# Two layer norms applied tile by tile on ScalarE, in place of GpSimd sweeps and a VectorE product

**Profile.** How to read it: one execution, slowest core, us unless ns; L and a number is a source line. 1 busy time by engine, 2 the same in 40 slices (tenths; PEclk the granted TensorE clock), 3 DMA queues, 4 the chain that set the end, 5 groups by cost and what they waited for, 6 DMA issues and landing times.

```text
span 721.3 us, 11672 instructions
## 1 busy us (share of the span) xinstructions
PE 668.0 (93%) x3796; PEld 578.9 (80%) x3796; DVE 519.4 (72%) x1256; ACT 344.3 (48%) x731; POOL 80.0 (11%) x64
## 2 busy tenths in 40 slices
PE   7988999799999999999999999999999989989975
PEld 6768888688898889888988789888988878867434
DVE  5877675777488767876687768866787478688675
ACT  4436346443553545444544454354535454522825
POOL 1030021021102030113002300211020002010000
PEclk8999999899999999999999999999999999999997
DMA  8730000000000100000000100010000000002308
GB/s 313 198 92 1 1 1 1 0 1 1 1 1 0 59 1 1 1 30 31 0 0 0 58 0 0 0 58 0 2 1 1 0 2 1 1 0 101 133 1 233
DMA packets 25562, 23.95 MB, mean 33 GB/s; under 512 B 2224, under 2 KB 19504, under 8 KB 25520
## 3 DMA queue, kind: packets, MB, share of 16 engines
q1 hardware_dynamic: 23360, 22.81, 9.6%
q10 hardware_dynamic: 2160, 0.61, 0.4%
HBM read 15.03 MB, written 8.39 MB: 32 GB/s over the span
## 4 chain that ended last, share of the span: by engine, by line
PE 55%; DVE 26%; issue 10%; ACT 6%; DMA 1%; POOL 1%; DVEq 0%; POOLq 0%; ACTq 0%; SPq 0%
PE bank L991 9%; PE bank L992 9%; PE bank L928 9%; PE bank L930 8%; PE bank L929 8%; PE bank L996 7%; DVE rec L708 3%; ACT cell_tanh L484 3%; PE bank L956 3%; DVE cell L697 2%; DVE rec_hi L604 2%; DVE cell L694 2%; DVE state_hi L604 2%; ACT gate L479 2%; DVE cand L692 1%
## 5 line engine op out<-in xcount | busy, mean ns | idle before, releaser
L479 ACT ACTIVATE gate<-bank,bias 128x258 f32<-128x258 f32 (+1 forms) x392 | 171.6, 505 | 185.6 <-PE bank L930 184.9
L928 PE MATMUL bank<-state_hi,wih_hi 128*128 128x258 f32 (+1 forms) x392 | 123.0, 314 | 15.4 <-DVE state_lo L606 10.0
L930 PE MATMUL bank<-state_hi,wih_lo 128*128 128x258 f32 (+1 forms) x392 | 118.2, 302 | 0.0
L929 PE MATMUL bank<-state_lo,wih_hi 128*128 128x258 f32 (+1 forms) x392 | 118.0, 301 | 0.0
L991 PE MATMUL bank<-adj_hi,y_hi 128*128 128x512 f32 x256 | 101.5, 397 | 0.5 <-DVE y_hi L604 0.4
L992 PE MATMUL bank<-adj_lo,y_hi 128*128 128x512 f32 x256 | 101.0, 394 | 0.0
L708 DVE TENSOR_TENSOR rec<-gate,cell_tanh 128x258 f32<-128x258 f32 (+1 forms) x104 | 56.3, 541 | 55.5 <-ACT cell_tanh L484 55.5
L484 ACT ACTIVATE cell_tanh<-cell 128x258 f32<-128x258 f32 (+1 forms) x112 | 50.5, 451 | 93.7 <-DVE cell L697 64.5
L928 PEld LDWEIGHTS bank<-state_hi,wih_hi 128*128 128x128 f32 x392 | 74.4, 190 | 24.6 <-DVE state_lo L606 10.3
L929 PEld LDWEIGHTS bank<-state_lo,wih_hi 128*128 128x128 f32 x392 | 74.6, 190 | 2.9 <-issue 0.2
L930 PEld LDWEIGHTS bank<-state_hi,wih_lo 128*128 128x128 f32 x392 | 74.5, 190 | 0.0
(11 more groups left out here) (156 smaller groups left out, 1202.3 us busy)
## 6 DMA issues: line engine op xcount, KB each, us to landing
hidden_scratch<-hb SPq DMA_DIRECT2D x16, 256.0 KB, 2.0
hidden<-hidden_scratch SPq DMA_DIRECT2D x4, 1024.0 KB, 9.0
out_dram<-xa SPq DMA_DIRECT2D x16, 256.0 KB, 2.9
xa<-adj_t_dram SPq DMA_DIRECT2D x7, 512.0 KB, 9.1
xa<-x_dram SPq DMA_DIRECT2D x7, 512.0 KB, 7.3
xa<-x_dram SPq DMA_DIRECT2D x2, 256.0 KB, 5.0
h<-adj_t_dram SPq DMA_DIRECT2D x1, 512.0 KB, 11.5
whh_first_stage<-whh_t_dram SPq DMA_DIRECT2D x2, 256.0 KB, 11.3
```

The source lines that it names most:

```text
L479: act.activation(gate[:, q, st.own], gate_ps[q][:, 0:n], ACT.Tanh if q == CELL else ACT.Sigmoid, bias=bias[:, (st.p - 1) * GATES + q:(st.p ...
L928: pe.matmul(bank, a_hi, b_hi, start=first, stop=False)
L929: pe.matmul(bank, a_hi, b_lo, start=False, stop=False)
L930: return pe.matmul(bank, a_lo, b_hi, start=False, stop=last)
```

**Timings so far.**

| what | value |
|---|---|
| median of three runs | 722.6 us |
| the profiled execution | 723.1 us, span 721.3 us |
| TensorE (PE) busy | 668.0 us, 93% |
| VectorE (DVE) busy | 519.4 us, 72% |
| ScalarE (ACT) busy | 344.3 us, 48% |
| GpSimd (POOL) busy | 80.0 us, 11% |
| GpSimd's centring of 128 x 1024, L349 | median 1.91 us, 14 times |
| GpSimd's product of 128 x 1024, L356 | median 1.97 us, 7 times |
| GpSimd's power for 8 values a partition, L410 | median 1.91 us, 15 times |
| VectorE's ReLU and product, L750 | median 1.22 us, 9 times |
| a steady period (302.28 to 379.60 for the same matmul) | 77.3 us |

**Reference program.**

```python
h = relu(layernorm(x))                     # first norm, over the 128 features
h = relu(adj @ (h @ Wg0 + bg0))            # two graph convolutions
h = relu(adj @ (h @ Wg1 + bg1))
for p in 1, 2, 3, 4:                       # LSTM over windows of p positions
    h[last position of each window] = lstm_last(Wih[p-1], Whh[p-1], windows(h, p))
x = x + h
h = relu(layernorm(x))                     # second norm
A_norm = adj + I                           # dinv = 1/sqrt(deg)
agg = (A_norm * dinv[:, None] * dinv[None, :]) @ h
x = x + batchnorm(relu(batchnorm(agg @ W1.T + b1)) @ W2.T + b2)
```

**Patch.** ScalarE applies each norm as `Relu(x * rstd - mean * rstd)`, one instruction for each of the eight tiles, with scale and shift per partition; for the second norm the factor is `rstd * dinv`. GpSimd now makes only the small factors and shifts. The eight tiles are run in two groups of four: for the second norm at the ends of k = 5 and 6, for the first at the ends of k = 12 and 13. VectorE takes the second norm's moments at k = 4 where it was k = 6. Graph 0's first norm stays on VectorE, and so does the second norm of the last graph.

```diff
-            def layernorm(g, which):
-                normalise_head(pool, g, which)
-                root(g, which)
-                if which == 0:
-                    normalise_tail(pool, g)
+            def scales(g, which):
+
+                moments_plus_eps(pool, g, which)
+                wait_past(pool, ln_done if which == 0 else f_scaled, g.count(1, 0))
+                root(g, which)
+                pool.wait_ge(ln_rstd[which], g.count(1, 1))
+                factor = rstd[:, 0, :]
+                if which == 1:
+                    factor = scale[:, :]
+                    pool.tensor_tensor(factor, rstd[:, 1, :], dinv[:, :], ALU.mult).then_inc(ln_scaled, 1)
+                    pool.wait_ge(ln_scaled, g.count(1, 1))
+                pool.tensor_tensor(shift[:, which, :], moments[:, which, :, 0], factor, ALU.mult).then_inc(ln_product[which], 1)
+                pool.wait_ge(ln_product[which], g.count(1, 0 if which == 0 else 1))
+                pool.tensor_tensor(shift[:, which, :], shift[:, which, :], minus_one[:, :], ALU.mult).then_inc(ln_shift[which], 1)
...
+            def normalised(g, which, tiles):
+                if 0 in tiles:
+                    act.wait_ge(ln_shift[which], g.count(1, 1))
...
+                for n in tiles:
+                    factor = rstd[:, 0, n:n + 1] if which == 0 else scale[:, n:n + 1]
+                    ins = act.activation(norm[:, n, :], xa[:, g.index, n, :], ACT.Relu, scale=factor,
+                                         bias=shift[:, which, n:n + 1])
+                if NT - 1 in tiles:
+                    ins.then_inc(ln_done if which == 0 else f_scaled, 1)
...
+                    if k in (5, 6) and ended is not None and lstm is not None:
+                        normalised(ended, 1, FIRST_TILES if k == 5 else LAST_TILES)
...
+                    if k in (12, 13) and coming is not None:
+                        normalised(coming, 0, FIRST_TILES if k == 12 else LAST_TILES)
...
             def features(g, tiles, part):
 
-                n = tiles.stop - tiles.start
-                dve.wait_ge(ln_rstd[1], g.count(1, part))
-                dve.tensor_tensor(scale[:, tiles], rstd[:, 1, tiles], dinv[:, tiles], ALU.mult).then_inc(ln_scaled, 1)
-                dve.wait_ge(ln_scaled, g.count(1, part))
-                dve.wait_ge(ln_centred[1], g.count(1, part))
-                dve.scalar_tensor_tensor(out=norm[:, tiles, :], in0=norm[:, tiles, :], scalar=0.0,
-                                         in1=scale[:, tiles].unsqueeze(2).broadcast_to([P, n, D]),
-                                         op0=ALU.max, op1=ALU.mult).then_inc(f_scaled, 1)
+                if is_last(g):
...
                 dve.wait_ge(f_scaled, g.count(1, part))
...
-                    if k == 6 and ended is not None and not alone:
+                    if k == 4 and ended is not None and not alone:
                         ln_moments_of(ended, 1)
```

More of the change, by code:

```diff
@@ L59, in kept @@
         return [r for r in self.runs if all(r % q != e for q, e in later)]
-FIRST_CONSTS, CONSTS, CONSTS_SET = 3, 15, 5
+FIRST_CONSTS, CONSTS, CONSTS_SET = 3, 15, 6
 EARLY_TILES = 4
@@ L220, in program @@
         minus_half = place("minus_half", [P, NT])
+        minus_one = place("minus_one", [P, NT])
+        shift = place("shift", [P, 2, NT])
         eps = place("eps", [P, NT])
@@ L284, in program @@
             sem("deg_step"), sem("rowsum_ps"), sem("dinv_diag"), sem("dinv_ps"), sem("dinv_ready"))
-        ln_stats, ln_moments, ln_veps, ln_rstd, ln_centred = (
+        ln_stats, ln_moments, ln_veps, ln_rstd, ln_product, ln_shift = (
             [sem(f"{name}{which}") for which in range(2)]
-            for name in ("ln_stats", "ln_moments", "ln_veps", "ln_rstd", "ln_centred"))
+            for name in ("ln_stats", "ln_moments", "ln_veps", "ln_rstd", "ln_product", "ln_shift"))
+        last_centred_set = sem("last_centred_set")
         ln_done = sem("ln_done")
@@ L333, in periods, with moments_plus_eps @@
                 one(j)
-        def normalise_head(eng, g, which):
+        def moments_plus_eps(eng, g, which):
             eng.wait_ge(ln_moments[which], g.count(1, 1))
             eng.tensor_tensor(veps[:, which, :], moments[:, which, :, 1], eps[:, :], ALU.add).then_inc(ln_veps[which], 1)
-            wait_past(eng, f_t_ps, g.count(NC, -2 * NC if which == 0 else 0))
-            if which == 0:
[L343 to L356, removed]
         block = ctx.enter_context(nc.Block())
@@ L402, in _ @@
             pool.memset(minus_half[:, :], -0.5).then_inc(consts_set, 1)
+            pool.memset(minus_one[:, :], -1.0).then_inc(consts_set, 1)
             pool.memset(eps[:, :], EPS).then_inc(consts_set, 1)
@@ L431, in stage @@
                     else:
-                        layernorm(ended, 1)
+                        scales(ended, 1)
                 if coming is not None:
-                    layernorm(coming, 0)
+                    scales(coming, 0)
             periods(pool, stage)
@@ L487, in half @@
                 return buffer[:, c * CH:(c + 1) * CH]
+            def normalised(g, which, tiles):
+                if 0 in tiles:
+                    act.wait_ge(ln_shift[which], g.count(1, 1))
+                    wait_past(act, f_t_ps, g.count(NC, -2 * NC if which == 0 else 0))
+                    if which == 0:
+                        wait_past(act, norm_t, g.count(NC, 0))
+                        wait_past(act, f_lo_set, g.count(1, -2))
+                    else:
+                        wait_past(act, norm_t, at_most(g.count(NC, 3 * NC), B * NC))
+                        wait_past(act, f_lo_set, g.count(1, 0))
+                for n in tiles:
[4 more added lines that the diff above has]
+                    ins.then_inc(ln_done if which == 0 else f_scaled, 1)
             def first_features(g, c):
@@ L546, in stage @@
                                     act.activation(whh_hi[:, p, :], whh_stage[p], ACT.Identity).then_inc(w_hi_ready, 1)
+                    if k in (5, 6) and ended is not None and lstm is not None:
+                        normalised(ended, 1, FIRST_TILES if k == 5 else LAST_TILES)
+                    if front is not None:
                         if k == 7:
@@ L622, in ln_moments_of @@
                 dve.wait_ge(ln_stats[which], g.count(1, 1))
-                wait_past(dve, ln_centred[which], g.count(1, 0))
+                wait_past(dve, ln_shift[which], g.count(1, 0))
                 fence(5 + 2 * which)
@@ L635, in _ @@
             ln_moments_of(Graph(0), 0, arriving=x_first_in)
-            normalise_head(dve, Graph(0), 0)
-            normalise_tail(dve, Graph(0))
+            moments_plus_eps(dve, Graph(0), 0)
+            by_tile = [P, NT, D]
+            dve.tensor_tensor(norm[:, :, :], xa[:, 0, :, :], moments[:, 0, :, 0].unsqueeze(2).broadcast_to(by_tile),
+                              ALU.subtract).then_inc(ln_shift[0], 1)
+            dve.wait_ge(ln_rstd[0], 1)
+            dve.wait_ge(ln_shift[0], 1)
+            dve.tensor_tensor(norm[:, :, :], norm[:, :, :], rstd[:, 0, :].unsqueeze(2).broadcast_to(by_tile),
+                              ALU.mult).then_inc(ln_done, 1)
             split_adjacency(range(EARLY_TILES))
@@ L743, in features @@
             def features(g, tiles, part):
-                n = tiles.stop - tiles.start
-                dve.wait_ge(ln_rstd[1], g.count(1, part))
-                dve.tensor_tensor(scale[:, tiles], rstd[:, 1, tiles], dinv[:, tiles], ALU.mult).then_inc(ln_scaled, 1)
-                dve.wait_ge(ln_scaled, g.count(1, part))
-                dve.wait_ge(ln_centred[1], g.count(1, part))
-                dve.scalar_tensor_tensor(out=norm[:, tiles, :], in0=norm[:, tiles, :], scalar=0.0,
-                                         in1=scale[:, tiles].unsqueeze(2).broadcast_to([P, n, D]),
-                                         op0=ALU.max, op1=ALU.mult).then_inc(f_scaled, 1)
+                if is_last(g):
+                    n = tiles.stop - tiles.start
+                    dve.wait_ge(ln_rstd[1], g.count(1, part))
+                    dve.tensor_tensor(scale[:, tiles], rstd[:, 1, tiles], dinv[:, tiles], ALU.mult).then_inc(ln_scaled, 1)
+                    dve.wait_ge(ln_scaled, g.count(1, part))
+                    dve.wait_ge(last_centred_set, part)
+                    dve.scalar_tensor_tensor(out=norm[:, tiles, :], in0=norm[:, tiles, :], scalar=0.0,
+                                             in1=scale[:, tiles].unsqueeze(2).broadcast_to([P, n, D]),
+                                             op0=ALU.max, op1=ALU.mult).then_inc(f_scaled, 1)
                 dve.wait_ge(f_scaled, g.count(1, part))
@@ L766, in last_centred @@
                 dve.wait_ge(ln_moments[1], g.count(1, 0))
-                dve.wait_ge(ln_centred[1], g.count(1, 0))
                 for n in range(c * TPC, (c + 1) * TPC):
@@ L780, in last_centred @@
                                   moments[:, 1, tiles, 0].unsqueeze(2).broadcast_to([P, TPC, D]),
```

(2 more changed lines are left out.)

**Effect.** The edit cost 2.7% of the run time.

The changed kernel took 741.9 us in the median of four runs (737.4 to 744.5), beside 721.6 us for the kernel before (four runs now, where the table above has three); the ratio is 1.0271, 95% interval 1.0243 to 1.0299. The profiled execution took 740.1 us, against 723.1 us.

The account below looks back on a forecast made before the run. TensorE is nearly always busy in a steady period of about 77 us, so only its waits count. 722.6 + 11 + 2 + 1 - 3.5 = 733 us, set to 730.5 for small VectorE gaps; range 721 to 737.

Parts of the forecast that it names:

- The wait grows by 2.2 us in five periods, 11 us: TensorE's 0.81 us wait for state_lo of the second two-step group grows 2.2 us in graphs 3 to 7: 11 us.
- its sum of 733: Whole kernel: 722.6 us before, plus costs of 11, 2 and 1 us, less a gain of 3.5 us.
- small gaps on VectorE might take up part of the moved moments: VectorE at the moments' new place: gaps may absorb part of them, so likeliest time 730.5 us, not 733.
- a wait costs its own length: TensorE's state_lo waits: 2.2 us more wait in each of five periods was counted as 11 us, with no clock term.
- 2 us for ScalarE's tiles in the drain: Drain period, with no aggregate in between: 2 us allowed for ScalarE's wait for GpSimd's chain and its four tiles.
- 1.1 us for four tiles: ScalarE's time for four tiles, estimated at 1.1 us from four gates of 258 columns that took 1.56 us together.
- Gains of 3.5 us from GpSimd's sweep: TensorE's 0.69 us wait behind VectorE's cast, stretched by GpSimd's 1.98 us sweep, goes: 5 times 0.7, or 3.5 us.
- The transposes at the start are held up by about 1 us: Early, where no older graph fills TensorE, the late tiles delay the transposes by about 1 us.
- VectorE's product of 1.22 us is worth about nothing: VectorE's 1.22 us product goes, but TensorE was busy around it, so the gain is about nothing.

**Why the prediction had the direction and missed the size.**

The forecast was 730.5 us, within 721 to 737; the kernel took 741.9 us, 20.3 us more than before and outside the range. The main cause of the loss is that the second norm's moments (2.2 us on VectorE) were moved from k = 6, where TensorE was running ahead, to k = 4, where VectorE sets the pace. With the second norm's eight tiles run at the end of k = 7 in both kernels, the one with the moments at k = 4 took 732.8 us and the one with them at k = 6 took 720.6 us: 12.3 us for that one line.

- **The wait grows by 2.2 us in five periods, 11 us.** As a wait this held: it grew from 0.7 or 0.8 us to between 3.0 and 3.4 us in just these five periods, by 2.3 to 2.7 us each, 12.7 us together. The forecast then took 2.5 us off its sum of 733, because small gaps on VectorE might take up part of the moved moments. They took up nothing: each wait grew by more than the 2.2 us of the moments.
- **The step that failed: a wait costs its own length.** The forecast had no term for TensorE's clock and so took it as full behind the longer waits. At three of the five steady waits, and twice in the drain, stretches of 5 us show a mean granted clock of 0.52 to 0.91, and at two of those waits and the drain's the first 344-column matmul takes 0.65 us in place of 0.42. With 11 small matmuls put into each wait, so that TensorE stayed active and nothing else came earlier, the kernel took 732.3 us and the clock stayed full: the lost clock was worth about 9.5 us, nearly half of the 20.3 us. That 732.3 us is close to the forecast's sum of 733 us is in part luck, since other terms were off in both directions: the waits grew by 12.7 us and not 11, the second norm's tiles on ScalarE cost 5.0 us even with the moments left where they were, and not 2, and the first norm's half gained 6.4 us and not 3.5.
- **2 us for ScalarE's tiles in the drain.** Too small. The gate behind the four tiles kept VectorE idle for 2.50 us, on top of the 2.2 us for the moments, and the idle 4.87 us on TensorE cost clock as well. With all eight tiles at k = 6 the wait was 2.25 us, the stretch around it 5.0 us shorter and the kernel 732.8 us, 9.0 us faster. The two profiled executions are only 5.4 us apart, nearly all of it in the drain; the rest of the 9.0 us between the medians is in no trace. The likely reason, not shown, is the granted clock, which differs from run to run (mean 0.963 to 0.977 against 0.973 to 0.979).
- **1.1 us for four tiles.** They took 1.65 us, 0.48 us for one. The estimate took less time for less width, but four gates of 258 columns took 1.54 to 1.56 us and four tiles of half the width, with a scale for each partition besides, took no less. The Trainium skill, "ScalarE: Activation LUTs", section "What ACT_TABLE_LOAD costs", gives 186 ns + 0.833 ns a column, 93 ns more for each per-partition operand, and 93 ns of overlap back to back; an estimate from that page for 128 columns with two such operands is 479 ns for one and 1.64 us for four, and the trace agrees. In the steady period it made little difference (0.28 us of idle time on VectorE).
- **Gains of 3.5 us from GpSimd's sweep.** Right in cause, too small in size: with only the first norm moved to ScalarE the kernel took 715.5 us, 6.4 us faster than before, and VectorE's cast took 0.30 us where it had taken 1.88 us. The forecast counted five waits of 0.7 us; the kernel before had four of this kind, of 0.56 to 0.70 us. But a steady period gave 0.9 to 1.0 us, more than its wait; where the rest came from is not shown. And there was a gain at the start that the forecast missed, where sweeps had held up VectorE's preparation of the weights: the stretch from the second convolution to TensorE's first wait for an LSTM gate took 18.7 us (32.05 to 50.73 us) in place of 20.7 us (33.47 to 54.22 us). VectorE before:

```profile
38.64 1.88 DVE L818 TENSOR_TENSOR bias<-bias_in 128x16 f32<-128x16 f32 x1
...
42.85 2.98 DVE L823 TENSOR_TENSOR whh_lo<-whh_first_stage,whh_hi 128x512 fp32r<-128x512 f32 x2
```

The same two rows in the changed kernel:

```profile
36.95 0.17 DVE L840 TENSOR_TENSOR bias<-bias_in 128x16 f32<-128x16 f32 x1
...
39.47 1.29 DVE L845 TENSOR_TENSOR whh_lo<-whh_first_stage,whh_hi 128x512 fp32r<-128x512 f32 x2
```

- **The transposes at the start are held up by about 1 us.** There is such a wait, 1.98 us at 116.91 us. The stretch around it (60.00 to 125.88 us, against 63.76 to 129.34 us before) grew by only 0.3 us. It grew by as much with only the first norm moved, where the kernel was faster all the same.
- **VectorE's product of 1.22 us is worth about nothing.** Not tested by itself. With the moments back at k = 6 and the second norm's tiles at k = 7 the kernel took 720.6 us, 5.0 us more than with only the first norm moved, so giving that product to ScalarE did not pay there either: the eight tiles held up the next gates, and TensorE then waited 1.76 us for VectorE in the drain in place of 0.50 us, and about 0.3 us in three steady periods where it had not waited.

Put together, by medians and from 721.9 us: first norm on ScalarE 6.4 us less; second norm on ScalarE with its moments where they were 5.0 us more; the moments at k = 4 12.3 us more; the tiles at k = 5 and 6 in place of k = 7 9.0 us more; together 741.8 us, where 741.9 us was measured. The last two each hold a share of lost clock.

It stays open why the clock falls behind some waits and not behind others of the same length: 3.44 us at 302.30 us left it at full speed, 3.43 us at 461.77 us did not.

**What to carry to other kernels.**

When an operation is moved so that another engine can start sooner, ask whether the engine that does it leads or follows at the new place: 2.2 us of VectorE work for each graph held nobody up where it stood behind `state_lo`, the operand of TensorE's next matmuls, and cost 12.3 us over the kernel when it stood two steps ahead of it. A wait on TensorE that grows to some 3 us can cost more than its length, through the clock: behind one of 3.43 us a period lasted 81.3 us in place of 79.0. Look at the durations of one matmul form behind such a wait. A change with several parts should be run part by part: here one half gained 6 us and hid in a loss of 20.

**What the runs showed of the hardware.**

- A lower granted clock followed quite short waits. With the moments at k = 4 and all eight tiles at k = 6, a wait of 2.88 us at 224.23 us was followed by a stretch of 5 us at 0.66. A wait of 1.94 us in the drain of the changed kernel (600.86 us) stands in a stretch at 0.66, where the same wait in the kernel before (590.38 us) left the next matmuls at full speed.
- GpSimd holds up VectorE with its sweeps but not with its power. In the kernel before, VectorE's `rec`, with two operands in SBUF, takes 1.76 us under the sweep; `rec_hi` and `rec_lo` take their usual 0.34 and 0.52 us under the power (the root, for 8 values a partition), which is recorded as just as long:

```profile
382.15 1.91 POOL L349 TENSOR_TENSOR norm<-xa,moments 128x1024 f32<-128x1024 f32 x1
...
382.67 1.76 DVE L708 TENSOR_TENSOR rec<-gate,cell_tanh 128x344 f32<-128x344 f32 x1 [0.56 <-ACT cell_tanh L484]
...
384.02 1.91 POOL L410 TENSOR_TENSOR rstd<-veps,minus_half 128x8 f32<-128x8 f32 x1
...
384.47 0.34 DVE L604 CAST rec_hi<-rec 128x344 fp32r<-128x344 f32 x1
384.84 0.52 DVE L606 TENSOR_TENSOR rec_lo<-rec,rec_hi 128x344 fp32r<-128x344 f32 x1
```

  The Trainium skill, "SBUF — State Buffer", section "Who interferes with whom", says that the two engines share one port pair and that whoever comes first has it for the whole instruction. The sweeps agree with that (`rec` ends 0.4 us behind the sweep), the power over eight values a partition does not: here the measurement decides.
